# Four query products ahead of the phase border, and a new interleaving of the expert stage's last token tiles

**Profile.** One profiled execution on the slowest core, in us unless ns is written; L12 is line 12 of the kernel. 1 busy time (PEld: TensorE's weight loads), 2 busy tenths in 40 slices (PEclk: granted clock), 3 DMA queues, 4 the chain that ended last, 5 costly groups with the idle time before them and its releaser, 6 DMA issues. The chain is left out here.

```text
span 1540.2 us, 25173 instructions
## 1 busy us (share of the span) xinstructions
PE 1433.3 (93%) x8344; PEld 1075.5 (70%) x8344; DVE 1139.3 (74%) x1570; ACT 614.4 (40%) x1082; POOL 740.9 (48%) x666
## 2 busy tenths in 40 slices
PE   4799999999999999999999979999779989999898
PEld 3578877877788788778777857777656645445567
DVE  4797898889988988988889856555757556666652
ACT  4344443434433444434344313553332224554541
POOL 3166657566666666575665553224546000222240
PEclk8899999999999999999999989999889969999989
DMA  5233232233323333322332227897155634555222
GB/s 186 84 121 103 93 117 90 96 123 116 102 72 119 107 111 95 116 89 95 119 120 75 69 66 262 322 400 249 52 190 213 153 119 127 153 157 137 83 83 83
DMA packets 89844, 202.79 MB, mean 132 GB/s; under 512 B 13752, under 2 KB 15416, under 8 KB 89512
## 3 DMA queue, kind: packets, MB, share of 16 engines
q1 hardware_dynamic: 86008, 189.50, 37.9%
q0 software_dynamic: 3760, 12.32, 2.4%
HBM read 169.29 MB, written 36.19 MB: 133 GB/s over the span
## 5 line engine op out<-in xcount | busy, mean ns | idle before, releaser
L929 DVE SCALAR_TENSOR_TENSOR ss_cv<-ss_pp,ss_cpar,ss_cv 128x511 f32<-128x511 f32 (+2 forms) x288 | 214.5, 746 | 27.0 <-ACT ss_cv L779 19.6
L949 DVE TENSOR_TENSOR_SCAN ss_Lm<-ss_daz,ss_id 128x1024 f32<-128x1024 f32 x64 | 198.5, 3101 | 0.4
L72 PE MATMUL ss_pp<-xT,wx 128*128 128x512 f32 x384 | 159.1, 414 | 13.9 <-PEq L61 9.0
L73 PE MATMUL ss_pp<-xT,wx 128*128 128x512 f32 x384 | 150.9, 393 | 0.0
L74 PE MATMUL ss_pp<-xT,wx 128*128 128x512 f32 x384 | 150.5, 392 | 0.0
L2510 ACT ACTIVATE fi_PT<-fi_p 128x512 f32<-128x512 f32 x160 | 89.8, 595 | 116.1 <-PE fi_p L2328 116.1
L1097 POOL TENSOR_TENSOR ss_CD<-ss_din,ss_Cc 128x1024 f32<-128x1024 f32 x48 | 120.0, 2499 | 20.4 <-ACT ss_Cc L799 20.4
L1124 POOL TENSOR_TENSOR ss_rstd<-ss_var,ss_half 128x1 f32<-128x1 f32 x64 | 67.5, 1054 | 117.4 <-DVE ss_var L1008 116.9
L1111 POOL TENSOR_TENSOR ss_z<-ss_zf,ss_z 128x512 fp32r<-128x512 f32 x64 | 102.6, 1604 | 28.7 <-ACT ss_z L845 28.7
L72 PE MATMUL ss_pt<-ss_wo,ss_z 128*128 128x512 f32 x256 | 108.0, 422 | 2.3 <-POOL ss_z L1111 2.3
L779 ACT ACTIVATE ss_cv<-ss_pp,ss_cpar 128x512 f32<-128x512 f32 x96 | 74.1, 771 | 87.2 <-PE ss_pp L74 87.2
(11 more groups left out here) (387 smaller groups left out, 3589.4 us busy)
## 6 DMA issues: line engine op xcount, KB each, us to landing
ss_daz<-daz_dram SPq DMA_DIRECT2D x64, 512.0 KB, 3.7
ss_stage<-w_pieces SPq DMA_DIRECT2D x102, 256.0 KB
ss_din<-din_dram SPq DMA_DIRECT2D x48, 512.0 KB, 5.2
mo_raw_gu<-w_gu SPq DMA_DIRECT2D x34, 512.0 KB, 5.3
mo_raw_dn<-w_dn SPq DMA_DIRECT2D x35, 256.0 KB, 6.8
y_dram<-x SPq DMA_DIRECT2D x31, 256.0 KB, 5.8
QK<-q_stack SPq DMA_DIRECT2D x32, 192.0 KB, 4.5
QK<-k_stack SPq DMA_DIRECT2D x32, 192.0 KB, 5.7
```

The source lines that it names most:

```text
L72: pe.matmul(out, lhs[0], rhs[0], start=start, stop=False)
L73: pe.matmul(out, lhs[0], rhs[1], start=False, stop=False)
L929: dve.scalar_tensor_tensor(cv[:, m % 2, i:], pp[:, m % 2, :L - i], cpar[:, m, KC - 1 - i:KC - i], cv[:, m % 2, i:], ALU.mult, ALU.add).the ...
L949: dve.tensor_tensor_scan(Lm[:, j % 2, :], daz[:, j % 2, :], id8[:].rearrange("p h t -> p (h t)"), 0.0, ALU.mult, ALU.add).then_inc(scan, 1)
```

**Timings so far.**

| what | before |
|---|---|
| median of three runs | 1538.44 us |
| profiled execution, its own time | 1542.26 us |
| span of that execution | 1540.2 us |
| PE busy / DVE / ACT / POOL | 93% / 74% / 40% / 48% |
| granted clock over the span | 0.965 |
| stretch 1061.20 to 1126.10 (end of the expert stage) | PE busy 47.46, DVE 37.10, ACT 23.92, POOL 31.35 us; granted clock 0.85 |
| stretch 1127.40 to 1200.00 (items of the projections) | PE busy 68.95, DVE 49.84, ACT 22.92, POOL 39.63 us; granted clock 0.97 |

**Task.**

```python
xn = _layernorm(x)
s = _L0_attn_ref(xn, ...)                 # state-space mixer
f = moe_out + shared_out                  # 16 experts, 2 per token, and a shared expert of width 512
x = x + s * _silu(f)                      # end of the expert stage: sum, gate, residual
xn = _layernorm(x)                        # written transposed into xT
...
# _L1_attn_ref
q, k, v = (proj(w) for w in (wq, wk, wv)) # 2 sequences x 512 tokens, 512 columns
q = _apply_rope(q, sin, cos)
k = _apply_rope(k, sin, cos)
```

**Patch.** The expert stage now runs units 5, 6 and 7 first, then all eight shared sums, and each engine has a new list of the tiles' steps. Query products of the first sequence (items 0 to 3) run in that stage between the transposes, each into a bank that a shared sum has left. These four banks are kept over the border. The projection stage begins with the copies of these four products and with item 4, rotates two items behind each of items 5 to 8, uses four banks in turn instead of two, loads the rotation tables first, and splits the key and value weights in four pieces each, one beside each of items 4 to 11. The items come in the order queries of both sequences, keys of both sequences. Shown is the core; names of helpers that only split an old one in two are left out.

```diff
-        pg = ctx.enter_context(nc.psum_tensor("mo_pg", [P, 2, 512], F32))
-        pu = ctx.enter_context(nc.psum_tensor("mo_pu", [P, 2, 512], F32))
...
+        first_bank = [pg[:, 0, :], pu[:, 0, :], pg[:, 1, :], pu[:, 1, :]]
...
             def down_shared(i):
 
                 pe.wait_ge(dnl, EB)
+                pe.wait_ge(y_d, NT)
                 pe.wait_ge(al_d, len(units) - (i < HB))
...
+            def first_queries(m):
+
+                pe.wait_ge(lo_d, HB)
+                pe.wait_ge(f_d, m + 3)
+                for k in range(KD):
+                    matmul3(pe, first_bank[m], both(wq, slice(None), k, slice(m * P, (m + 1) * P)),
+                            both(xT, slice(None), k, slice(0, L)), k == 0, k == KD - 1)
+
             pe.wait_ge(act_d, NT)
             pe.wait_ge(atl_d, NT)
-            for u in range(FIRST, LAST):
-                shared(u)
-            pe.wait_ge(y_d, NT)
-            for i in range(HB):
+            gate_half(5)
+            up_half(5)
+            gate_half(6)
+            up_half(6)
+            gate_half(7)
+            up_half(7)
+            for i in range(0, 6):
                 down_shared(i)
-            shared(LAST)
-            for i in range(HB, TT):
-                down_shared(i)
-                if i > HB:
-                    turn_x1(i - HB - 1)
-            for i in range(HB - 1, TT):
+            turn_x1(0)
+            down_shared(6)
+            turn_x1(1)
+            down_shared(7)
+            for i in range(2, 5):
                 turn_x1(i)
+            first_queries(0)
+            first_queries(1)
+            turn_x1(5)
+            first_queries(2)
+            turn_x1(6)
+            turn_x1(7)
+            first_queries(3)
...
-            for u in range(FIRST, LAST):
-                silu_shared(u)
-                high_shared(u)
-            for i in range(2):
-                first_part(i)
-            for i in range(TT):
+            silu_shared(5)
+            silu_shared(6)
+            high_shared(5)
+            first_row(0)
+            high_shared(6)
+            first_row(1)
+            silu_shared(7)
+            first_row(2)
+            weigh_x1(0)
+            high_shared(7)
+            first_row(3)
+            first_row(4)
+            for i in range(1, 4):
                 weigh_x1(i)
-                if i + 2 < TT:
-                    first_part(i + 2)
-                if i == HB - 2:
-                    silu_shared(LAST)
-                if i >= 3:
-                    normalise(i - 3)
-                if i == HB - 1:
-                    high_shared(LAST)
-                if i >= HB + 1:
-                    high_x1(i - HB - 1)
-            for i in range(TT - 3, TT):
-                normalise(i)
-                high_x1(i - 2)
-            for i in range(TT - 2, TT):
-                high_x1(i)
+            first_row(5)
+            normalise(0)
+            weigh_x1(4)
+            high_x1(0)
+            normalise(1)
+            first_row(6)
+            weigh_x1(5)
+            normalise(2)
+            high_x1(1)
+            normalise(3)
+            high_x1(2)
+            high_x1(3)
+            normalise(4)
+            weigh_x1(6)
+            first_row(7)
+            normalise(5)
+            high_x1(4)
+            weigh_x1(7)
+            high_x1(5)
+            normalise(6)
+            normalise(7)
+            high_x1(6)
+            high_x1(7)
...
-            EARLY = NG + 4
-            for n in range(EARLY):
-                fetch(n)
-            for i in range(TT):
-                if i < TT - 1:
-                    residual(i)
-                if i:
-                    root(i - 1)
-                for n in range(EARLY + 2 * i, min(EARLY + 2 * i + 2, len(pairs))):
-                    fetch(n)
-            root(TT - 1)
+            for i in range(0, 13):
+                fetch(i)
+            residual(0)
+            fetch(13)
+            root(0)
+            residual(1)
+            fetch(14)
+            residual(2)
+            root(1)
+            residual(3)
+            root(2)
+            residual(4)
+            fetch(15)
+            root(3)
+            root(4)
+            residual(5)
+            root(5)
+            residual(6)
+            root(6)
+            root(7)
...
-            for u in range(FIRST, LAST):
-                shared(u)
-            both_parts(0)
-            for i in range(TT - 1):
-                both_parts(i + 1)
-                add(i)
-                if i >= 1:
-                    weighed(i - 1)
-                if i >= 2:
-                    statistics(i - 2)
-                if i >= 3:
-                    shifted(i - 3)
-                if i == HB - 1:
-                    shared(LAST)
-                if i >= HB + 1:
-                    low_x1(i - HB - 1)
-            add(TT - 1)
-            weighed(TT - 2)
-            statistics(TT - 3)
-            shifted(TT - 4)
-            weighed(TT - 1)
+            product_shared(5)
+            low_shared(5)
+            product_shared(6)
+            both_rows(0)
+            low_shared(6)
+            both_rows(1)
+            product_shared(7)
+            add(0)
+            both_rows(2)
+            weighed(0)
+            low_shared(7)
+            both_rows(3)
+            add(1)
+            statistics(0)
+            weighed(1)
+            add(2)
+            both_rows(4)
+            shifted(0)
+            weighed(2)
+            add(3)
+            statistics(1)
+            weighed(3)
+            add(4)
+            statistics(2)
+            weighed(4)
+            both_rows(5)
+            shifted(1)
+            shifted(2)
+            add(5)
+            low_x1(0)
+            statistics(3)
+            both_rows(6)
+            statistics(4)
+            shifted(3)
+            low_x1(1)
+            add(6)
+            weighed(5)
+            shifted(4)
+            low_x1(2)
+            low_x1(3)
+            statistics(5)
+            weighed(6)
+            shifted(5)
+            both_rows(7)
+            add(7)
+            statistics(6)
+            weighed(7)
             residual_last()
-            low_x1(TT - 6)
-            statistics(TT - 2)
-            shifted(TT - 3)
-            statistics(TT - 1)
-            low_x1(TT - 5)
-            shifted(TT - 2)
-            low_x1(TT - 4)
-            shifted(TT - 1)
-            for i in range(TT - 3, TT):
+            shifted(6)
+            statistics(7)
+            low_x1(4)
+            shifted(7)
+            for i in range(5, 8):
                 low_x1(i)
...
-        items = [(b, i, m) for b in range(NB) for i in range(2) for m in range(KD)]
-        N = len(items)
+        items = [(b, i, m) for i in range(2) for b in range(NB) for m in range(KD)]
+        N, DONE = len(items), KD
+        bank = [pq[:, 0, :], pl[:, 0, :], pq[:, 1, :], pl[:, 1, :]]
...
+            for dst, src in ((rot[:], rot_dram), (cos[:], cos_dram), (sin[:], sin_dram)):
+                sp.dma_start(dst, src).then_inc(ldc, 16)
             for i, src in ((1, w_k), (2, w_v)):
                 sp.dma_start(stage[:, i - 1].rearrange("p k n -> p (k n)"), src).then_inc(ld[i - 1], 16)
-                if i == 1:
-                    for dst, src in ((rot[:], rot_dram), (cos[:], cos_dram), (sin[:], sin_dram)):
-                        sp.dma_start(dst, src).then_inc(ldc, 16)
...
             for n, (b, i, m) in enumerate(items):
+                if n < DONE:
+                    continue
                 if i == 1 and b == 0:
-                    pe.wait_ge(wl_d[0], 1)
-                if n >= 2:
-                    pe.wait_ge(raw_d, n - 1)
+                    pe.wait_ge(wl_d[0], m + 1)
+                pe.wait_ge(raw_d, n - 3)
                 for k in range(KD):
-                    last = matmul3(pe, pq[:, n % 2, :], both(w[i], slice(None), k, slice(m * P, (m + 1) * P)),
+                    last = matmul3(pe, bank[n % 4], both(w[i], slice(None), k, slice(m * P, (m + 1) * P)),
                                    both(xT, slice(None), k, slice(b * L, (b + 1) * L)), k == 0, k == KD - 1)
                 last.then_inc(proj, 1)
-                if n:
+                if n > 2 * DONE:
                     rotate(n - 1)
+                elif n > DONE:
+                    rotate(2 * (n - DONE - 1))
+                    rotate(2 * (n - DONE - 1) + 1)
...
-            def high(i):
-                act.wait_ge(ld[i - 1], 16)
-                act.activation(w[i][0][:], stage[:, i - 1], ACT.Copy).then_inc(wh_d, 1)
-
-            high(1)
+            def high_keys(m):
+                act.wait_ge(ld[0], 16)
+                part = (slice(None), slice(None), slice(m * P, (m + 1) * P))
+                act.activation(w[1][0][part], stage[:, 0, :, m * P:(m + 1) * P], ACT.Copy).then_inc(wh_d, 1)
+
+            def high_values(k):
+                act.wait_ge(ld[1], 16)
```

(88 more changed lines are left out.)

**Forecast.** A chain of engines, not one busy engine, was taken to bound the stretch from the last routed tile to the projections' end; 1538.4 - 7 (border) - 3 (projections) = 1528.4 us, predicted as 1528.5 us, range 1520 to 1537.

**After the run.** The kernel now needs 0.51% less time.

The kernel after the change takes 1530.74 us (median of seven runs, 1528.22 to 1534.39), the one before in the same rounds 1540.2 us (1537.37 to 1542.61). The ratio is 0.9949, 95% interval 0.9934 to 0.9964: about 7.9 us faster (5.5 to 10.2). The forecast was 1528.5 us, 1520 to 1537, faster.

What follows compares the result with a forecast made beforehand.

Steps and rivals of the forecast that it cites:

- The border was to come 7 us earlier: End of the expert stage: new order and shorter tail bring the border to the projections about 7 us earlier.
- The eight shared sums were to end 4 us earlier: Expert stage, TensorE: without the 2.26 us wait for the eighth shared unit and slow matmuls, sums end some 4 us earlier.
- The tail from the last add to the last split of xT: Expert stage's end: the last tile's latency, 14.7 us from last sum to last split of xT, should take about 11.
- the fourth query product: Expert stage's end, TensorE: the last moved query product trails by a microsecond.
- The projections were to take 3 us less: Projection stage: VectorE and GpSimd pace one item in 3.07 us, TensorE took up to 3.63; only about 3 us gained.
- The rotations were to start no earlier behind the border: Projection stage's start: first rotation still waits for two other products, the first slow after an idle stretch; no earlier start.
- GpSimd's split pieces stretch VectorE: Projection stage: GpSimd's weight splits, 4.61 us whole, stretch VectorE also when cut in four, limiting the gain to about 3 us.
- my case of a slower kernel: Query products hold transposes 5 to 7 back 8 us, GpSimd's pieces add 1.15 us to eight items: 1543 us; slower 0.06.

**Why the prediction was right, and where its second half was wrong.**

**The cause of the gain is the new order of steps in the expert stage's end.** It shortened that stretch by 8.47 us (65.90 to 57.43). With the new order alone, no product moved and the old projection stage, the stretch took 56.52 us and the kernel was 9.2 us faster than before (ratio 0.994, 0.9918 to 0.9962). The query products moved in the old order, with the new projection stage, made it 10 us slower (ratio 1.0065, 1.0045 to 1.0085). So the products are not what pays at this border: beside the new order they add 0.9 us to the stretch, and the kernels with and without them cannot be told apart by time (1530.74 and 1530.17 us).

**That the time came within the range is in part luck.** The forecast took 7 us off at the border and 3 us behind it. Measured were 8.5 us less and 1.8 us more, so an error of 1.5 us in one sense stands beside one of 4.8 us in the other.

**The border was to come 7 us earlier: right, 8.5 us.** Two pieces of that sum were off, in opposite ways.
- The eight shared sums were to end 4 us earlier, which was to bring everything behind them forward as much. They ended 6.1 us earlier, counted from unit 5's first matmul (1106.91 - 1061.46 before, 1101.04 - 1061.66 after): I had counted one wait of 2.26 us and the slow matmuls behind it, and missed a second wait of 2.26 us, ahead of the first sum, that the trace before also has. But this did not set the end, and the last add came only 3.1 us earlier (49.94 to 46.84 us from unit 5). With only unit 7 moved ahead of the sums, the stretch shrank by 1.52 us, and VectorE still added the sums of tiles 6 and 7 4.61 us apart, as before: the steps in between in its list, one of them a wait of 1.36 us for ScalarE, spaced them, not TensorE.
- The tail from the last add to the last split of xT was to fall from 14.7 to 11 us. It fell from 14.65 to 7.91 us, and this is the larger part of the gain. Within the tail VectorE's work fell from 9.98 to 6.74 us, since the new list does more of the earlier tiles' steps ahead of the last add, and its idle time from 4.67 to 1.17 us. The adds of tiles 6 and 7 now stand further apart than before, 6.81 us (1101.69 and 1108.50).

Together with the fourth query product, which trails by 1.4 us, that gives 3.1 + 6.7 - 1.4 = 8.4 us. Of the 9.4 us that the order gives by itself, moving unit 7 alone gave 1.5, and the rest of the new lists 7.9 on top of it. Which engine's list does most of that was not tried.

**The projections were to take 3 us less: wrong, they took 1.8 us more.** The step that failed was to let TensorE, VectorE and GpSimd's splits alone set the pace of this stage's items, and to put the wait for a store at nothing. The first items now reach their stores while the transfers issued at the border are still running. The first item's store stood behind two loads of 1 MB and eight stores of x1, and took 10.1 us from its issue until it released ScalarE; the wait was 7.37 us there, 4.08 us on TensorE, and the next key product ran its first matmuls 0.43 us apart instead of 0.23. With those eight stores issued behind later items instead, the stage took 95.94 us, 6.1 us less than with the change and 2.7 to 4.3 us less than the old stage, which took 98.65 and 98.66 us in two runs and 100.26 us in the profile before. So about 3 us were there, and the collision took twice as much. In the time of the whole kernel the change with and without those stores moved is not told apart: 1528.42 us with the stores moved (ratio to the kernel before 0.993, 0.9914 to 0.9946) and 1530.74 us (0.9949, 0.9934 to 0.9964). The Trainium skill, "DMA: Bandwidth & Descriptors", section "Queues, rings and completion order", says that each DMA engine consumes the descriptors of one ring in order; the trace agrees: the two DMAs of the first item's store landed 7.0 and 9.6 us after their issue behind the stores of x1, and 2.8 and 3.0 us with those moved away.

**The rotations were to start no earlier behind the border: wrong, and the first store came earlier still, into those transfers.** I expected the first product behind the border to be slow again; it ran at 0.23 us a matmul (granted clock 1.00), and the first rotation started 6.25 us behind the border's first DMA, 7.34 before. The cut of the key weights' split gave more: the first item's sum on VectorE took 4.59 us beside the whole split (4.61 us on GpSimd), and 0.69 us with the change, where the first quarter comes later (at 1141.87). So the first item's store was issued 10.2 us behind the border, 15.6 before (1129.28 - 1119.09 and 1142.96 - 1127.36). The last store of x1 landed some 17 us behind the border in both kernels; before, the transfers were all but done when the first item's store came.

**GpSimd's split pieces stretch VectorE: right, but little.** With the stores of x1 out of the way, eight items beside which pieces are split took 3.28 us each (first parts of the third and the eleventh item at 1135.58 and 1161.84 us), against 3.07 in the kernel before: 0.2 us an item, 1.7 us over eight, far from the 1.15 us an item, a quarter of the whole split's 4.61 us, that my case of a slower kernel assumed. The Trainium skill, "SBUF — State Buffer", section "Who interferes with whom", says that a VectorE instruction with two SBUF inputs contends with a GpSimd one that reads SBUF; here VectorE's add of two SBUF tiles took 0.69 us by itself (at 1134.13) and 1.76 us beside GpSimd's product (at 1140.69), which agrees.

**The slower case that I named did not come.** In it query products held transposes 5 to 7 back by 8 us, beside those 1.15 us an item. They did not: with the order alone transpose 5 started 46.98 us after unit 5 (1109.16 - 1062.18), with the products 48.42 us (1110.08 - 1061.66), 1.4 us later, and transpose 6 started 51.76 us after unit 5 in both. The sum of that case was off too: 8 us and eight times 1.15 us on top of 1528.4 make 1545.6 us, not 1543.

The profiles of single executions differ by some microseconds in the attention stage, which none of these kernels changes (305.6 to 312.6 us), and the two of the kernels before and after are slower than the medians (1542.26 and 1534.39 us, medians 1540.2 and 1530.74). Comparisons of stages here rest on the stretches, and those of kernels on the times.

**What to carry to other kernels.**

Where several engines work through in-order lists, an idle engine is not by itself a chance: here the order of the engines' lists was worth 9 us, and filling TensorE's idle time at the stage's end nothing there. Look for steps that keep the same spacing when their producer comes earlier (here two adds on VectorE, 4.61 us apart in both cases): what stands between them in the lists is then a candidate for reordering. Before work is moved ahead of a stage's border, look at what the border's transfers will then collide with: an item that comes early can meet a DMA queue that used to be empty by the time it came.

**What the runs showed of the hardware.**

- A store can be slow for what was issued ahead of it: the same 512 and 256 KB landed 7.0 and 9.6 us after their issue behind 4 MB of loads and stores, and 2.8 and 3.0 us without the stores of x1 there. Those eight stores were issued 36 to 57 us later, and the stage became 6.1 us shorter.
- One VectorE sum of two 128x512 tiles took 0.69 us by itself, 1.76 us beside a GpSimd product of 1.29 us, and 4.59 us beside a GpSimd split of 4.61 us. Cut in pieces of 1.7 us, the split held the items up by 0.2 us each.
- TensorE's granted clock after an idle stretch depended on more than its length. After 1.95 us behind the border, following a dense stretch at full clock, the next product ran at 0.23 us a matmul (granted clock 1.00). In the run with the products in the old order an idle stretch of the same 1.95 us, following transposes with idle stretches of 3.88 and 3.52 us before them, was followed by matmuls 0.43 us apart (granted clock 0.50). In the kernel before, a wait of 2.26 us ahead of the first sum left the matmuls at 0.23 us, and one of 2.26 us ahead of the fifth did not (0.43 us at first). I had forecast slow matmuls at the border, and they did not come.
